# One half of the row statistics moved from VectorE to ScalarE and TensorE, and the chunks put in a loop

**Profiler page.** One profiled execution on the slowest core, in us unless ns is written; L12 is line 12 of the kernel. 1 busy time (PEld: TensorE's weight loads), 2 busy tenths in 40 slices (PEclk: granted clock), 3 DMA queues, 4 the chain that ended last, 5 costly groups with the idle time before them and its releaser, 6 DMA issues. The chain is left out here.

```text
span 2593.9 us, 40132 instructions
## 1 busy us (share of the span) xinstructions
PE 2343.3 (90%) x14088; PEld 1821.0 (70%) x14088; DVE 2177.9 (84%) x2992; ACT 1720.0 (66%) x2840; POOL 1821.5 (70%) x899
## 2 busy tenths in 40 slices
PE   8999999999999999999999987656999999999994
PEld 3566666666766766766666666445988988988984
DVE  3899999999999999999999999986667567566564
ACT  3788888888888888887888887632334334334344
POOL 2698898988988988988889889532435435436467
PEclk9999999999999999999999999956999999999997
DMA  2212222222112222212221221112122222222252
GB/s 88 66 58 66 66 69 71 75 63 76 58 66 66 74 66 74 72 60 74 66 74 58 66 82 42 41 65 69 36 68 57 57 65 56 61 63 62 58 197 110
DMA packets 88226, 179.08 MB, mean 69 GB/s; under 512 B 8896, under 2 KB 51136, under 8 KB 88016
## 3 DMA queue, kind: packets, MB, share of 16 engines
q1 hardware_dynamic: 73136, 154.11, 18.0%
q0 software_dynamic: 14880, 22.29, 4.5%
HBM read 140.19 MB, written 36.18 MB: 68 GB/s over the span
## 5 line engine op out<-in xcount | busy, mean ns | idle before, releaser
L443 POOL TENSOR_TENSOR dbu<-du,b_all 128x2048 f32<-128x2048 f32 x255 | 1157.1, 4545 | 164.7 <-DVE hst L709 115.6
L532 ACT ACTIVATE da<-delta,a_neg 128x512 f32<-128x512 f32 x1008 | 694.0, 692 | 186.1 <-DVE hst L709 181.6
L709 DVE TENSOR_TENSOR_SCAN hst<-da,carry,dbu 128x512 f32<-128x512 f32 x504 | 617.7, 1265 | 10.9 <-ACT da L532 10.8
L709 DVE TENSOR_TENSOR_SCAN hst<-da,dbu 128x512 f32<-128x512 f32 x504 | 589.1, 1205 | 26.8 <-ACT da L532 21.0
L1921 PE MATMUL gu<-x_part,w_part 128*128 128x384 f32 (+1 forms) x2304 | 501.9, 367 | 10.2 <-issue 4.4
L1921 PEld LDWEIGHTS gu<-x_part,w_part 128*128 128x128 f32 x2304 | 415.3, 194 | 46.9 <-issue 13.2
L639 DVE SCALAR_TENSOR_TENSOR yacc<-hd,c_tok,yacc 128x512 f32<-128x512 f32 x512 | 371.8, 726 | 20.5 <-PE hd L846 19.1
L846 PE MATMUL hd<-ident,hst 128*128 128x128 f32 x2048 | 318.9, 278 | 76.1 <-DVE yacc L639 74.1
L846 PEld LDWEIGHTS hd<-ident,hst 128*128 128x128 f32 x2048 | 231.4, 141 | 219.7 <-issue 99.8
L846 PEld LDWEIGHTS w<-ident,hst 128*128 128x128 f32 x2048 | 237.9, 141 | 200.8 <-issue 102.9
L519 ACT ACTIVATE hTC<-w,c_tok 128x512 f32<-128x512 f32 x512 | 346.3, 676 | 16.4 <-PE w L846 16.4
(11 more groups left out here) (276 smaller groups left out, 2878.3 us busy)
## 6 DMA issues: line engine op xcount, KB each, us to landing
b_all<-b_rows SPq DMA_DIRECT2D x128, 512.0 KB, 3.6
xT<-in_xT SPq DMA_DIRECT2D x16, 514.0 KB, 5.1
xT_r<-in_xT SPq DMA_DIRECT2D x16, 512.0 KB, 5.1
x_rows<-in_x SPq DMA_DIRECT2D x16, 512.0 KB, 5.0
x_dram<-x SPq DMA_DIRECT2D x16, 512.0 KB, 3.0
acc_dram<-x SPq DMA_DIRECT2D x16, 512.0 KB, 4.5
w_raw<-in_wg SPq DMA_DIRECT2D x8, 1024.0 KB
w_raw<-in_wu SPq DMA_DIRECT2D x8, 1024.0 KB
```

Of the source, the lines that this page charges most:

```text
L443: nc.gpsimd.tensor_tensor(dbu[DBU[n]][:], du[parity][:], b_n, ALU.mult).then_inc(dbu_ready, 1)
L532: nc.scalar.activation(da_bank[t % 2][:], delta[parity][:, t, :], ACT.Exp, scale=a_neg[:, t, n:n + 1]).then_inc(da_ready, 1)
L709: nc.vector.tensor_tensor_scan(hst[DBU[n]][:, t, :], decay[:], dbu[DBU[n]][:, t, :], initial, ALU.mult, ALU.add).then_inc(scanned, 1)
```

**Timings so far.**

| what | value |
|---|---|
| time, median of 3 | 2594.36 us (2593.5 to 2595.69) |
| the profiled execution's own time | 2595.69 us |
| its span in the profile | 2593.9 us |
| TensorE busy | 2343.3 us (90%) |
| VectorE busy | 2177.9 us (84%) |
| ScalarE busy | 1720.0 us (66%) |
| GpSimd busy | 1821.5 us (70%) |
| mean granted clock | 0.966 |

**Reference program.**

```python
# first layer, cut
u, res = split(x @ W_in)                 # 512 each
u = silu(conv3(u)); dt, Bm, Cm = split(u @ W_x)
delta = softplus(dt @ W_dt + b_dt)
h = exp(delta * A) * h + delta * u * Bm  # scan over tokens, 16 states
y = (h . Cm + u * D_param) * silu(res)
x = layernorm(x + y @ W_out)             # mean and variance over the 256
# second layer: router, top 2 of 8 experts, silu(x wg) * (x wu) @ wd, weighted sum
x = layernorm(x + moe(x))
```

**Change tried.** The residual and the moments of row blocks 0 and 1 leave VectorE. TensorE adds x to the product with W_out by one more matmul per block, with the identity as weights; ScalarE copies the PSUM bank to SBUF with the row sum as its accumulated output, makes the negative mean, and squares the centred rows with the sum of squares accumulated; GpSimd turns these sums into a variance. Blocks 2 and 3 stay as they were. Fill "o1" has one part more, and its bank is now released by ScalarE's read in slot 25. Chunks 1 to 12 are emitted as a loop of six passes of two chunks, so that their wait values and addresses are worked out from the loop's counter in registers; the first chunk and the last four stages stay written out.

```diff
--- before.py
+++ after.py
@@ -39,17 +39,17 @@
 FRONT = ["xd", "ud0", "ud1", "cT"] + [f"d{t}" for t in range(DT)]
 RAW = [f"u{t}" for t in range(DT)]
 CLOSE = ["C0", "C1", "o0", "o1", "xt0", "xt1", "lg"]
-VECTOR_READ = ("o0", "o1")
+VECTOR_READ = ("o0",)
 EARLY_SLOT, EARLY_AT, EARLY_BANK, EARLY_STATE = 20, 16, 1, 4
 DA_ORDER = sorted(range(64), key=lambda slot: EARLY_AT + 0.5 if slot == EARLY_SLOT else slot)
 
 
 FILL_AT = {"r0": (0, 1, 1), "r1": (1, 1, 3), "C0": (0, 4), "C1": (1, 5), "r2": (0, 8, 8), "r3": (1, 10, 12),
-           "o0": (0, 14, 17, 19, 19), "o1": (1, 21, 21, 22, 23), "xd": (0, 23, 25, 25, 25), "cT": (0, 27),
+           "o0": (0, 14, 17, 19, 19), "o1": (1, 21, 21, 22, 22, 23), "xd": (0, 23, 25, 25, 25), "cT": (0, 27),
            "u0": (1, 28, 30, 30, 32, 32, 32), "d0": (0, 30), "d1": (1, 33), "d2": (0, 35),
            "u1": (1, 37, 39, 40, 40, 41, 42), "d3": (0, 39), "ud0": (0, 45), "u2": (1, 46, 46, 47, 48, 50, 50),
            "xt0": (0, 49), "xt1": (1, 53), "ud1": (0, 54), "u3": (1, 55, 55, 58, 58, 59, 61), "lg": (1, 62)}
-READ_AT = {"r0": 4, "r1": 5, "C0": 5, "C1": 11, "r2": 14, "r3": 16, "xd": 27, "cT": 30, "u0": 34, "d0": 31,
+READ_AT = {"r0": 4, "r1": 5, "C0": 5, "C1": 11, "r2": 14, "r3": 16, "o1": 25, "xd": 27, "cT": 30, "u0": 34, "d0": 31,
            "d1": 36, "d2": 38, "d3": 40, "u1": 45, "ud0": 48, "u2": 53, "xt0": 53, "xt1": 54, "ud1": 55, "u3": 61,
            "lg": 63}
 BEFORE_TURN = ('C0', 'd0', 'd3', 'lg', 'o1', 'r0', 'u3', 'ud0', 'ud1')
@@ -57,8 +57,7 @@
 SLOTS = NST * DT
 BEST_TWO_AT = 12
 SEED_AT, ACC_READ_AT = (7, 10), (7, 8)
-SILU_AT, EXP_AT, LN_AT, NORM_AT = 19, (43, 46), (49, 50), (41, 44, 45, 46)
-SUM_LATE_AT = 24
+SILU_AT, STATS_AT, EXP_AT, LN_AT, NORM_AT = 19, 26, (43, 46), (49, 50), (41, 44, 45, 46)
 GATE_AT, SMALL_AT, ADD_AT, DU_AT = {4: 1, 6: 0}, 9, 15, 15
 
 
@@ -128,7 +127,7 @@
         same = [x for x in self.fills if self.fill_at[x][0] == self.fill_at[name][0]]
         k = same.index(name)
         if k and same[k - 1] in VECTOR_READ:
-            pe.wait_ge(rows_summed, self.c * LT - (LB if same[k - 1] == "o0" else 0))
+            pe.wait_ge(rows_summed, self.c * 2)
         else:
             wait_over(pe, ring_read, self.nth_read(same[k - 1]) + 1 if k else self.base_read())
         late = [x for x in same if self.fill_at[x][1] > EARLY_SLOT]
@@ -156,8 +155,9 @@
 def over_chunks(eng, emit):
 
     emit(Stage(0, 0, True, True, True, False))
-    for c in range(1, CHUNKS - 3):
-        emit(Stage(c, c % 2, True, True, True, True))
+    with eng.Fori(0, (CHUNKS - 4) // 2) as i:
+        emit(Stage(i * 2 + 1, 1, True, True, True, True))
+        emit(Stage(i * 2 + 2, 0, True, True, True, True))
     emit(Stage(CHUNKS - 3, 1, True, True, True, True))
     emit(Stage(CHUNKS - 2, 0, True, True, False, True))
     emit(Stage(CHUNKS - 1, 1, True, False, False, True))
...
@@ -404,11 +411,18 @@
                                                 ).then_inc(gated, 1)
                     if n == SMALL_AT and s.close:
 
-                        pool.wait_ge(moments_ready, c * LT)
-                        nc.gpsimd.tensor_tensor(var_eps[:], mean_var[:, :, 1], eps[:], ALU.add).then_inc(var_ready, 1)
-                        nc.gpsimd.tensor_scalar(minus_mean[:], mean_var[:, :, 0], -1.0, None, ALU.mult
+                        pool.wait_ge(moments_ready, c * 2)
+                        nc.gpsimd.tensor_tensor(var_eps[:, 2:], mean_var[:, :, 1], eps[:, 2:], ALU.add
                                                 ).then_inc(var_ready, 1)
-                        pool.wait_ge(var_ready, c * 2)
+                        nc.gpsimd.tensor_scalar(minus_mean[:, 2:], mean_var[:, :, 0], -1.0, None, ALU.mult
+                                                ).then_inc(var_ready, 1)
+                        pool.wait_ge(squares_ready, c)
+                        nc.gpsimd.tensor_tensor(var[:, 0:2], sq_sum[:, 0:2], one_by_dm[:, 0:2], ALU.mult
+                                                ).then_inc(var_ready, 1)
+                        pool.wait_ge(var_ready, c * 4 - 1)
+                        nc.gpsimd.tensor_tensor(var_eps[:, 0:2], var[:, 0:2], eps[:, 0:2], ALU.add
+                                                ).then_inc(var_ready, 1)
+                        pool.wait_ge(var_ready, c * 4)
                         nc.gpsimd.tensor_tensor(rstd[:], var_eps[:], minus_half[:], ALU.pow).then_inc(rstd_ready, 1)
                         pool.wait_ge(rstd_ready, c)
                         nc.gpsimd.tensor_tensor(shift[:], minus_mean[:], rstd[:], ALU.mult).then_inc(shift_ready, 1)
@@ -503,6 +517,10 @@
                 elif what == "C":
                     last = nc.scalar.activation(yT[:, :, j * P:(j + 1) * P], bank[:].rearrange(
                         "p (t q) -> p t q", t=DT), ACT.Copy)
+                elif what == "o":
+                    for l in O_BLOCKS[j]:
+                        last = nc.scalar.activation(resid[:, l, :], bank[:, l % 2 * DM:(l % 2 + 1) * DM], ACT.Copy,
+                                                    accum_out=row_sum[:, l:l + 1])
                 elif what == "xt":
                     last = nc.scalar.activation(x1T[:, j, :], bank[:], ACT.Copy)
                 else:
@@ -579,12 +597,23 @@
                         half = slice(h * (DT // 2), (h + 1) * (DT // 2))
                         nc.scalar.activation(tmp[:, half, :], tmp[:, half, :], ACT.Ln, bias=1.0
                                              ).then_inc(soft_step, 1)
+                    if slot == STATS_AT and s.close:
+
+                        act.wait_ge(ring_read, s.nth_read("o1") + 1)
+                        wait_over(act, x1_stored, c * 32 - 32)
+                        pair = slice(O_BLOCKS[1][0], O_BLOCKS[1][-1] + 1)
+                        nc.scalar.activation(minus_mean[:, pair], row_sum[:, pair], ACT.Copy,
+                                             scale=-1.0 / DM).then_inc(mean_ready, 1)
+                        act.wait_ge(mean_ready, c)
+                        for l in O_BLOCKS[1]:
+                            last = nc.scalar.activation(x1[:, l, :], resid[:, l, :], ACT.Square,
+                                                        bias=minus_mean[:, l:l + 1], accum_out=sq_sum[:, l:l + 1])
+                        last.then_inc(squares_ready, 1)
                     if slot in NORM_AT and s.close:
 
                         l = NORM_AT.index(slot)
                         if l == 0:
                             act.wait_ge(shift_ready, c)
-                            wait_over(act, x1_stored, c * 32 - 32)
                         nc.scalar.activation(x1[:, l, :], resid[:, l, :], ACT.Identity, bias=shift[:, l:l + 1],
                                              scale=rstd[:, l:l + 1]).then_inc(x1_ready, 1)
 
@@ -641,26 +670,27 @@
                     scalar=c_tok[parity][:, l, RANK + NST + n:RANK + NST + n + 1],
                     in1=yacc[parity][:, l, :], op0=ALU.mult, op1=ALU.add).then_inc(summed, 1)
 
-            def sum_rows(s, name):
+            def sum_rows(s):
 
                 c = s.c
                 dve.wait_ge(rows_loaded, c * 16)
-                dve.wait_ge(ring_full, s.nth_full(name) + 1)
+                dve.wait_ge(ring_full, s.nth_full("o0") + 1)
                 wait_over(dve, x1_ready, c * LT - LT)
-                for l in O_BLOCKS[int(name[1])]:
-                    nc.vector.tensor_tensor(resid[:, l, :], gen_bank[s.fill_at[name][0]][:, l % 2 * DM:(l % 2 + 1) * DM],
+                for l in O_BLOCKS[0]:
+                    nc.vector.tensor_tensor(resid[:, l, :], gen_bank[s.fill_at["o0"][0]][:, l % 2 * DM:(l % 2 + 1) * DM],
                                             x_rows[:, l, :], ALU.add).then_inc(rows_summed, 1)
 
-            def measure_rows(s, name):
-
-                dve.wait_ge(rows_summed, s.c * LT - (LB if name == "o0" else 0))
-                for l in O_BLOCKS[int(name[1])]:
-                    nc.vector.bn_stats(stats[:, l, :], resid[:, l, :]).then_inc(rows_measured, 1)
-
-            def aggregate_rows(s, name):
-
-                for l in O_BLOCKS[int(name[1])]:
-                    nc.vector.bn_aggr(mean_var[:, l, :], stats[:, l, :]).then_inc(moments_ready, 1)
+            def measure_rows(s):
+
+                c = s.c
+                dve.wait_ge(rows_summed, c * 2)
+                for l in O_BLOCKS[0]:
+                    nc.vector.bn_stats(stats[:, l - 2, :], resid[:, l, :]).then_inc(rows_measured, 1)
+
+            def aggregate_rows(s):
+
+                for l in O_BLOCKS[0]:
+                    nc.vector.bn_aggr(mean_var[:, l - 2, :], stats[:, l - 2, :]).then_inc(moments_ready, 1)
 
             chain = [0]
 
@@ -714,20 +744,14 @@
                         if s.main:
                             add_state(s, s.state_before(n, 1), 0)
                         if s.close:
-                            sum_rows(s, "o0")
-                            measure_rows(s, "o0")
```

(38 more changed lines are left out.)

**After the run.** The kernel now needs 0.59% more time.

The changed kernel took 2611.12 us (2604.57 to 2618.58, six runs) beside 2596.29 us of the kernel before (2593.5 to 2597.32, six runs): a ratio of 1.0059, 95% interval 1.0042 to 1.0078, or 15 us slower. Forecast were 2587 us and a gain.

The account below looks back on a forecast made before the run. VectorE was taken to pace the scan stage. The sum was 2594 - 30 (VectorE) + 11 (ScalarE waits) + 2 (TensorE) + 10 (loop) = 2587 us, range 2568 to 2610.

Parts of the forecast that it names:

- VectorE is the pace of the scan stage: Scan stage: VectorE, busy 1477 of 1520 us, sets the pace, its scans idle mostly for ScalarE's decay tile, 1.6 us.
- 2.0 us a chunk off VectorE, 30 us in all.: Closing chunks: VectorE loses two adds, two statistics passes, two aggregations; 2.0 us each, 30 us at most over 15 chunks.
- A third comes back as waits for ScalarE's burst.: ScalarE's added 2.0 to 2.8 us per chunk comes as a burst with only two decay banks; 11 us lost.
- TensorE gets two matmuls, 2 us.: TensorE, not the pace, gets two added matmuls of 0.38 us per chunk; 2 us lost.
- Five returns and the entry of the loop at 1.5 to 2 us each, 10 us: Chunks 1 to 12 as six loop passes: entry and five returns cost 1.5 to 2 us each, 10 us.
- Register arithmetic hides behind the scans: Looped chunks: wait values worked out in registers should hide behind scans of 1.27 us.
- the rival that it costs 2 us a chunk, 24 us: Twelve looped chunks: register arithmetic before waits lengthens round trips about 2 us each; about 2630 us at worst; slower: 0.29.

**Why the prediction was wrong.**

**Main cause.** The kernel got 15 us slower (2611.12 against 2596.29 us) because its chunks became a loop, at whose returns TensorE and ScalarE stand for about 3 us. The loop alone, with the statistics left on VectorE, took 2610.7 us against 2589.1 us for the kernel before, run again beside it: 21.6 us. The moved statistics alone, with the chunks written out, took 2589.5 against 2589.1 us: nothing. The prediction had it the other way round, 17 us net for the statistics and 10 us against them for the loop.

**"VectorE is the pace of the scan stage": the step that failed.** It was read from a mean of 97% busy, and from 1.6 us that the scans of one group had waited for ScalarE's decay tile. The other group in the same stretch (900 to 1062 us of the kernel before) had waited longer:

```profile
L709 DVE TENSOR_TENSOR_SCAN hst<-da,dbu 128x512 f32<-128x512 f32 x43 | 50.5, 1207 | 3.1 <-ACT da L532 2.2 <-POOL dbu L443 0.5
```

From slot 23 to slot 34 of a chunk's 64 TensorE, which computes the next chunk's projections there (a train of fills among the turns of the states), ran without a gap in chunks 1 to 13. ScalarE had to wait 1.86 us for one of these fills, u0 (2.18 us in even chunks), before it could go on with the decays; VectorE then waited 0.78 us in odd and 1.41 us in even chunks. In each of these chunks the three engines came back into step there. With VectorE's adds and statistics of row blocks 0 and 1 cut to a sixteenth of their columns and no work put elsewhere, the kernel took 2588.3 against 2589.1 us. With three matmuls of 128x512 per chunk left out of TensorE's train it took 2569.1 against 2591.9 us, and only then did the moved statistics save something, 10.1 us more (2559.0 us).

**"2.0 us a chunk off VectorE, 30 us in all."** What was spared between two scans was 1.6 us, as neighbouring instructions overlap by up to a tenth of a microsecond each. The size was nearly right and its worth was zero, as it lay ahead of a wait.

**"A third comes back as waits for ScalarE's burst."** Its two reads of 378 ns, two squares of 500 ns and their small companions make about 2 us in slots 25 and 26, as forecast, and delayed one scan by 0.5 us. That cost counts only where the train on TensorE is shortened; in the kernel as it stands it was swallowed by the same wait as the saving. The 11 us put on it, like the 30 us above, therefore measured nothing.

**"TensorE gets two matmuls, 2 us."** They cost nothing. They stand in slots 21 to 23, just ahead of the train, and the train began and ended at the same offsets with and without them.

**"Five returns and the entry of the loop at 1.5 to 2 us each, 10 us": the second step that failed, by its size.** Returns do cost, but the loop alone cost 21.6 us, twice the term, of which the entry was 0.3 us. The price came from a stage in which one engine was seen to stand for 1.5 us. In the scan stage of the kernel with the loop alone TensorE and ScalarE both stood for about 3 us at each return (15.5 and 13.8 us in five), which held the scans for 1.7 to 2.0 us; and after a stall TensorE's granted clock was 0.50, 1.2 GHz, for a few microseconds, in which four transposes took 1.06 us instead of 0.60. That cost 1.1 to 2.1 us more per return, 16.5 us for the five together in the profiled execution, the slowest of its four. In the profile of the changed kernel the slow clock cost something at three returns of five, and the five came to 13.7 us. With three passes of four chunks, and so two returns, the loop cost 14.8 us instead of 21.6; by these medians a return is worth 2.3 us, five of them 11 to 12 us of the 21.6. By the profiles the five make 16.5 us of 19.9 us at the start of the last scan. The rest isn't placed, but for the 2.6 us told of below.

The Trainium skill, page "Runtime: NRT & Kernel Launch", section "Instruction fetch mechanics", says that instructions are prefetched in sequence, and that a taken branch to a target outside what is held stalls the engine until a DMA has fetched it. This case's traces agree as far as they show it: in the scan stage stalls of 2.5 to 3.5 us with no releaser but "issue" occur at the returns only, and the branch of the loop on TensorE, six times in the kernel with the loop alone, took 82 ns where the loop was left and 3.4 to 3.9 us at the five returns:

```profile
L159 PEldq COMPARE_BRANCH  x6: 82/3597/3916, 362.0 to 1395.1; - x6
```

No view here shows the fetch itself. The queue of instruction packets q14 carried 137 packets in the changed kernel against 93 before, but in the kernels with the loop alone it carried 127 with five returns and 121 with two, so the number of returns explains little of the growth.

**"Register arithmetic hides behind the scans", and the rival that it costs 2 us a chunk, 24 us.** It mostly hides: outside the returns, twelve looped chunks were 2.6 us longer together, the same with six passes and with three. That it is the registers that make these 2.6 us is argued, not isolated. The measured 2611 us lies between the rival's two figures, 2605 and 2630 us, but not by its mechanism; and its 2605 us "with half of it" doesn't add up, as half of the 24 us gives 2594 + 2 + 10 + 12 = 2618 us.

**Still open.** The loop alone measured 1.0085 and the whole change 1.0059, with intervals that overlap (1.0068 to 1.0101, and 1.0042 to 1.0078). In the profiles the last scan started 19.9 and 15.7 us later than in the kernel before; of these 4.2 us the returns with and without the slow clock make 3, and the last two chunks of the stage, which are written out and keep some of the statistics' saving, 1.8; against that, the changed kernel's first scan started 0.4 us later. Some 5 us of the loop with three passes aren't placed. In its chunk 14 the granted clock was 0.50 for some microseconds at 1547 us, and in the loop alone at 1640 us, with no return near, where the kernel before had full clock from 96 to 1697 us; what brings this about isn't shown. The stretch from the end of the last scan to the first expert matmul took 112.5 us before and 115.3 us after, but also 115.6 us with the loop alone, 113.8 us with three passes and 116.9 us with the statistics alone, so it isn't shown whether ScalarE's new work in the tail has a part in it.

**What to carry to other kernels.**

A mean busy share near 100% doesn't make an engine the pace. Look, in one period, for the slots in which it waits at all, follow the releaser one engine further, and check whether that engine's train there has any gap: work saved ahead of such a wait was worth nothing here. Leaving most of the work out, as with VectorE's adds and statistics here, prices the ceiling of a change before anything is rebuilt. And don't fold a tightly coupled pipeline into a loop in passing: price its returns in the stage where they fall, and with the lower clock that may follow.

**What the runs showed of the hardware.**

- A return of a loop in the scan stage held TensorE for 2.7 to 3.5 us and ScalarE for 2.5 to 3.2 us (twelve returns in three kernels); VectorE showed no stall by "issue" of more than 0.2 us at any return.
- Behind such a stall TensorE's granted clock fell to 0.50 at all five returns of the kernel with the loop alone, but at only three of five in the changed kernel and one of two with three passes. The changed kernel's runs spread over 14 us (2604.57 to 2618.58), those of the kernel before over 4 us.
- A looped chunk of 101 us was about 0.2 us longer than a written-out one, returns and entry aside. That this is the price of wait values from registers is argued, not isolated.
